# A graph network on one core: order of TensorE's products in the scatter, waits for lookups, start of the scatter and the end in parts

### Which function is being tuned?

```python
h2  = einsum(relu(einsum(x, weight1) + bias1), weight2)      # relations: 8 rows per node
x = layernorm(x + relu(segment_sum(h2[src, rel_type] * norm, dst) + bias2))
a = exp(e - seg_max[dst]) / seg_sum[dst]                     # attention over edges
x = layernorm(x + elu(segment_sum(x[src] * a, dst)))
for _ in range(2): y = segment_sum(dinv[r] * dinv[c] * y[c], r)   # y = x at first
x = layernorm(x + y)
gate = silu(edge_attr @ W1.T + b1) @ W2.T + b2 + adapt(emb[z[src]], emb[z[dst]])
agg  = segment_sum(gate * x[dst] * cw * mj, src) / segment_sum(mj, src)
x = x + layernorm(x + agg) * gamma + beta
x = layernorm(x)                                             # 6250 x 48 out
```

### Which lines change?

On TensorE, each place of the scatter makes the hidden layer and the gate first, then the attention's take, the three counts and the give. The embedding lookups are waited for in chunks of two tiles on three semaphores in turn, and GpSimd starts a chunk's lookups once the chunk three before it is written; before, VectorE waited for 6, 14 and 30 of them. At the start of the scatter stage VectorE lets the queues go before it takes the relations' sums, ScalarE runs one Silu ahead, waits for the fields only before its first copy, and the first layernorm enters the loop at place 4 instead of 0. The end (node tiles 0 to 18, 18 to 36, 36 to 49) runs both layernorms in three interleaved parts with the squares on ScalarE, and each part is stored when it is ready. Parts of the diff that only carry semaphore counts are left out.

```diff
-        EMB_FROM = (0, 6, 20, SLOTS)
+        EMB_AHEAD = 3
+
+        def embs_in(n):
+
+            c = n // CHUNK
+            return (s_embg, s_emb2, s_emb3)[c % EMB_AHEAD], 16 * CHUNK * (c // EMB_AHEAD + 1)
+
+        EMBS_0, EMBS_2 = (16 * CHUNK * len(range(i, CHUNKS, EMB_AHEAD)) for i in (0, 2))
+        assert CHUNK * CHUNKS == SLOTS
         EARLY, REL_CONSTS = 3, 6
 
         PREP_FROM = 8
@@ -470,7 +478,8 @@
         MAX_AT = 12
         COS_AT = max(COUNT_AT) + 1 + 21 // 3
         assert COS_AT < GROUPS_IN
-        NORM_AT = 7
+        FIRST_NORM_AT = 4
+        NORM_AT = FIRST_NORM_AT + 7
...
+        ENDS = ((0, 18), (18, 36), (36, N_BUCKETS))
+        ENDS_ORDER = (0, 1, 2)
...
-            sp.wait_ge(s_tab, 1)
             full = N_NODES // P
-            sp.dma_start(A["out"][0:full * P, :].rearrange("(b p) w -> p b w", p=P), X[:, 0:full, :]).then_inc(s_out, 16)
-            sp.dma_start(A["out"][full * P:N_NODES, :], X[0:N_NODES - full * P, full, :]).then_inc(s_out, 16)
-            sp.wait_ge(s_out, 32)
+            for i, c in enumerate(ENDS_ORDER):
+                a, b = ENDS[c]
+                sp.wait_ge(s_tab, i + 1)
+                sp.dma_start(A["out"][a * P:min(b, full) * P, :].rearrange("(b p) w -> p b w", p=P), X[:, a:min(b, full), :]) \
+                    .then_inc(s_out, 16)
+                if b > full:
+                    sp.dma_start(A["out"][full * P:N_NODES, :], X[0:N_NODES - full * P, full, :]).then_inc(s_out, 16)
+            sp.wait_ge(s_out, 16 * (len(ENDS) + 1))
 
...
-            for done, b0, b1 in zip((s_embg, s_emb2, s_emb3), EMB_FROM, EMB_FROM[1:]):
-                for b in range(b0, b1):
-                    gather_embs(embs0, b, done)
+            for b in range(SLOTS):
+                if b % CHUNK == 0 and b >= EMB_AHEAD * CHUNK:
+                    pool.wait_ge(s_h2, b - EMB_AHEAD * CHUNK + 1)
+                gather_embs(embs0, b, embs_in(b)[0])
...
                 for q in range(PLACES):
+                    if q + 1 < QUADS_IN:
+                        hidden(q + 1, s_attr)
+                    if q < QUADS_IN:
+                        gate(q)
                     for n in steps_at(q):
                         if n < SGROUPS:
                             attend_take(n)
-                        count_cells(3 * (n - 3))
-                    if q + 1 < QUADS_IN:
-                        hidden(q + 1, s_attr)
-                    for n in steps_at(q):
-                        count_cells(3 * (n - 3) + 1)
-                    if q < QUADS_IN:
-                        gate(q)
-                    for n in steps_at(q):
-                        count_cells(3 * (n - 3) + 2)
+                        for u in range(3):
+                            count_cells(3 * (n - 3) + u)
                         if 0 <= n - 3 < SGROUPS:
                             attend_give(n - 3)
...
+                if near and q == 0:
+                    act.wait_ge(s_fields, 1)
...
-                act.wait_ge(s_fields, 1)
+                act.activation(small[:, 1, 0:1], zeros_c[:, 0:1], ACT.Silu)
                 for q in range(PLACES):
...
-                answer("sqrt", small[:, 3, :])
-                answer("sqrt", small[:, 3, :])
+
+                def squares(i, c):
+
+                    a, b = ENDS[c]
+                    act.wait_ge(s_mean, SUPERS + i + 1)
+                    act.activation(Q[:, a:b, :], V[:, a:b, :], ACT.Square).then_inc(s_dev, 1)
+
+                def roots(c):
+
+                    answer("sqrt", small[:, 3, ENDS[c][0]:ENDS[c][1]])
+
+                squares(0, 0)
+                squares(1, 1)
+                roots(0)
+                squares(2, 2)
+                roots(1)
+                squares(3, 0)
+                roots(2)
+                roots(0)
+                squares(4, 1)
+                squares(5, 2)
+                roots(1)
+                roots(2)
...
-                if n in EMB_FROM:
-                    i = EMB_FROM.index(n)
-                    dve.wait_ge((s_embg, s_emb2, s_emb3)[i], 16 * (EMB_FROM[i + 1] - n))
+                if n % CHUNK == 0:
+                    dve.wait_ge(*embs_in(n))
...
             def near_rest():
+                dve.memset(red[:, 1, 0:1, 0], 0.0).then_inc(s_go, 1)
+                bias_rows()
                 relations()
-                bias_rows()
-                dve.tensor_scalar(steep_c[:, :], place_c[:, 0:1], -STEEP, PEAK, ALU.mult, ALU.add)
-                dve.tensor_copy(place_ps, iota[:, 0:P])
-                dve.memset(red[:, 1, 0:1, 0], 0.0).then_inc(s_go, 1)
-                dve.wait_ge(s_go, 1)
                 mult_t = mj_t[:, :]
                 link(dve.tensor_tensor(mult_t, mult_t, cw, ALU.mult))
                 link(dve.tensor_scalar(count_i, dst_i[:, :], P - 1, None, ALU.bitwise_and))
                 dve.tensor_copy(cw, count_i).then_inc(s_fields, 1)
+                dve.tensor_scalar(steep_c[:, :], place_c[:, 0:1], -STEEP, PEAK, ALU.mult, ALU.add)
+                dve.tensor_copy(place_ps, iota[:, 0:P])
                 dve.wait_ge(s_fields, 1)
...
-                queue = [first_norm()]
+                queue = []
                 for q in range(PLACES):
+                    if q == FIRST_NORM_AT:
+                        queue.append(first_norm())
...
-                last_rows()
                 link(dve.tensor_scalar(small[:, 5, :], small[:, 5, :], 1e-8, None, ALU.max))
                 link(dve.reciprocal(small[:, 5, :], small[:, 5, :]))
-                link(dve.tensor_tensor(V[:, :, :], V[:, :, :], bc(small[:, 5, :]), ALU.mult))
-                finish()
+                last_rows()
+
+                def of_end(c):
+
+                    a, b = ENDS[c]
+                    wide = lambda s: s[:, :, None].to_broadcast([P, b - a, FEAT])
+                    return V[:, a:b, :], X[:, a:b, :], Q[:, a:b, :], small[:, 3, a:b], small[:, 5, a:b], wide
+
+                def deviations(c):
+
+                    v, _, _, mean, _, wide = of_end(c)
+                    link(dve.tensor_reduce(mean, v, AX_X, ALU.add))
+                    link(dve.tensor_scalar(mean, mean, 1.0 / FEAT, None, ALU.mult))
+                    dve.tensor_tensor(v, v, wide(mean), ALU.subtract).then_inc(s_mean, 1)
+
+                def summed(c):
+
+                    v, x, _, _, inverse, wide = of_end(c)
+                    link(dve.tensor_tensor(v, v, wide(inverse), ALU.mult))
+                    link(dve.tensor_tensor(v, v, x, ALU.add))
+                    deviations(c)
+
+                def variances(i, c):
+
+                    _, _, q, mean, _, _ = of_end(c)
+                    dve.wait_ge(s_dev, SUPERS + i + 1)
+                    link(dve.tensor_reduce(mean, q, AX_X, ALU.add))
+                    dve.tensor_scalar(mean, mean, 1.0 / FEAT, LN_EPS, ALU.mult, ALU.add).then_inc(s_sq, 1)
+
+                def normed(c, to):
+
+                    v, _, _, mean, _, wide = of_end(c)
+                    asked()
+                    link(dve.reciprocal(mean, mean))
+                    return dve.tensor_tensor(to, v, wide(mean), ALU.mult)
+
+                def shifted_rows(c):
+
+                    v, x, _, _, _, _ = of_end(c)
+                    row = [P, ENDS[c][1] - ENDS[c][0], FEAT]
+                    link(dve.tensor_tensor(v, v, gamma[:, None, :].to_broadcast(row), ALU.mult))
+                    link(dve.tensor_tensor(v, v, beta[:, None, :].to_broadcast(row), ALU.add))
+                    link(dve.tensor_tensor(v, v, x, ALU.add))
+
+                summed(0)
+                summed(1)
+                variances(0, 0)
+                summed(2)
+                variances(1, 1)
+                link(normed(0, of_end(0)[0]))
+                shifted_rows(0)
+                deviations(0)
+                variances(2, 2)
+                link(normed(1, of_end(1)[0]))
+                shifted_rows(1)
+                variances(3, 0)
+                deviations(1)
+                link(normed(2, of_end(2)[0]))
+                normed(0, of_end(0)[1]).then_inc(s_tab, 1)
+                shifted_rows(2)
+                deviations(2)
+                variances(4, 1)
+                normed(1, of_end(1)[1]).then_inc(s_tab, 1)
+                variances(5, 2)
+                normed(2, of_end(2)[1]).then_inc(s_tab, 1)
...
```

More of the change, by code:

```diff
@@ L1082, in _ @@
                 gather(1, x1_table, FEAT, lambda t: meta_b_i[:, t, M_SRC:M_SRC + 1])
-                pool.wait_ge(s_m2, 16 * (SLOTS - EMB_FROM[2]) + 32 * GROUP)
+                pool.wait_ge(s_m2, EMBS_2 + 32 * GROUP)
                 by_s = lambda t: meta_a_i[:, t, R_DST - FEAT:R_DST - FEAT + 1]
@@ L2616, in far_rest @@
                 dve.tensor_tensor(V[:, :, :], X[:, :, :], bc(dinv[:, :]), ALU.mult).then_inc(s_ytab, 1)
-                dve.wait_ge(s_m2, 16 * (SLOTS - EMB_FROM[2]) + 32 * GROUP)
+                dve.wait_ge(s_m2, EMBS_2 + 32 * GROUP)
                 for k in (2, 3):
@@ L2631, in far_rest @@
                 layernorm(X[:, :, :])
```

(4 more changed lines are left out.)

### Where does the old version spend its time?

One profiled execution on the slowest core, in us unless ns is written; L12 is line 12 of the kernel. 1 busy time (PEld: TensorE's weight loads), 2 busy tenths in 40 slices (PEclk: granted clock), 3 DMA queues, 4 the chain that ended last, 5 costly groups with the idle time before them and its releaser, 6 DMA issues.

```text
span 5473.9 us, 122145 instructions
## 1 busy us (share of the span) xinstructions
PE 3559.1 (65%) x46840; PEld 2818.4 (51%) x46841; DVE 4021.2 (73%) x7176; ACT 2629.2 (48%) x5516; POOL 3974.9 (73%) x4023
## 2 busy tenths in 40 slices
PE   8355555555555555347767767677676768988884
PEld 7355555433333333225545555555555568977774
DVE  5554555666666666628878888888888888789998
ACT  2121111111111111226667667676676767888884
POOL 3677777777777777677777777777777764349995
PEclk7555555555555555556666666676666679999997
DMA  5566522232222222124444444444444446878884
GB/s 170 185 205 204 158 58 58 57 69 58 59 60 58 60 58 58 36 44 75 80 76 76 82 79 76 78 79 77 79 77 76 83 88 188 231 197 217 212 213 120
DMA packets 1135473, 576.34 MB, mean 105 GB/s; under 512 B 752580, under 2 KB 1074512, under 8 KB 1134754
## 3 DMA queue, kind: packets, MB, share of 16 engines
q1 hardware_dynamic: 1029985, 457.40, 35.7%
q0 software_dynamic: 104896, 110.96, 9.7%
HBM read 399.84 MB, written 168.16 MB: 104 GB/s over the span
## 4 chain that ended last, share of the span: by engine, by line
POOL 50%; issue 15%; DVE 11%; PE 10%; SPq 6%; DMA 4%; ACT 3%; POOLq 0%; DVEq 0%; ACTq 0%
POOL ring L1025 28%; POOL by_src L1036 13%; PE ps L1591 4%; SPq L850 2%; POOL meta_b L1162 2%; POOL meta_b L1159 2%; DMA meta_a<-in_attrT 2%; DVE dst_i L2761 2%; DVE meta_b L2751 2%; SPq L847 1%; DVE big L2782 1%; DVE meta_b L2992 1%; PE ps L1198 1%; POOL ring L1162 1%; POOL VQ L1162 1%
## 5 line engine op out<-in xcount | busy, mean ns | idle before, releaser
L1036 POOL DMA_INDIRECT by_src<-meta_a,row_src x1612 | 1626.1, 1009 | 533.8 <-issue 480.8
L1025 POOL DMA_INDIRECT ring<-h_table,meta_b x1616 | 1615.9, 1000 | 533.2 <-issue 490.0
L1658 ACT ACTIVATE ring<-ring,meta_b 128x48 f32<-128x48 f32 x1616 | 386.1, 321 | 1728.8 <-DMA ring<-h_table,meta_b 1728.8
L1366 PE MATMUL ps<-ring,WX 128*128 128x48 bf16 x2188 | 417.2, 237 | 898.3 <-DVE row_src L2387 898.3
L1366 PEld LDWEIGHTS ps<-ring,WX 128*128 128x128 bf16 x2188 | 367.3, 168 | 919.1 <-DVE row_src L2387 919.1
L1404 PE MATMUL ps<-meta_a,w1T 40*48 40x256 f32 x806 | 377.9, 564 | 499.3 <-DMA meta_a<-in_attrT 335.5
L2751 DVE TENSOR_TENSOR meta_b<-big,ps 128x1152 bf16<-128x1152 bf16 (+1 forms) x546 | 698.6, 1280 | 0.0
L1496 PE MATMUL ps<-WX,meta_b 128*128 128x49 bf16 (+1 forms) x14742 | 546.1, 195 | 17.8 <-ACT meta_b L1751 9.4
L1496 PEld LDWEIGHTS ps<-WX,meta_b 128*128 128x128 fp8e4 (+1 forms) x14742 | 533.2, 104 | 19.1 <-ACT meta_b L1751 9.7
L2386 DVE TENSOR_TENSOR row_src<-ring 128x384 f32<-128x384 f32 x202 | 112.6, 558 | 583.5 <-ACT ring L1658 582.6
L1544 PE MATMUL ps<-dst_i,meta_b 128*128 128x128 bf16 x2450 | 378.6, 279 | 126.6 <-DVE meta_b L2751 61.8
(11 more groups left out here) (379 smaller groups left out, 8955.0 us busy)
## 6 DMA issues: line engine op xcount, KB each, us to landing
by_src<-default SPq DMA_DIRECT2D x44, 1456.0 KB
meta_a<-by_src SPq DMA_DIRECT2D x229, 234.0 KB, 3.9
rb<-lo_rows SPq DMA_DIRECT2D x202, 256.0 KB
rb<-src_rows SPq DMA_DIRECT2D x273, 144.0 KB
rb<-dst_rows SPq DMA_DIRECT2D x273, 144.0 KB
meta_a<-in_attrT SPq DMA_DIRECT2D x402, 80.0 KB
ring<-h_table,meta_b POOLq DMA_INDIRECT x1616
by_src<-meta_a,row_src POOLq DMA_INDIRECT x1612
```

The lines of the kernel that those rows point to most:

```text
L1025: pool.indirect_dma_start(ring[:, gg % RING, j, 0:width], None, table, bass.IndirectOffsetOnAxis(ap=index(g * GROUP + j), axis=0)) \
L1036: pool.indirect_dma_start(by_src, bass.IndirectOffsetOnAxis(ap=row_src[:, t:t + 1], axis=0), rec[:, q % RECS, j, :], None).then_inc(s_sc[q ...
L1366: mm = pe.matmul(acc_of(FROM[T] + h, FEAT), hot_w[:, g % 2, h, :, j], rows, start=False, stop=False, skip_group_check=True)
L1658: scaled = act.activation(row, row, ACT.Copy, scale=meta_b[:, t, M_NORM:M_NORM + 1])
```

### How fast was the old version?

| what | before |
|---|---|
| time, median of 3 runs | 5474.88 us (5469.04 to 5477.78) |
| profiled execution, its own time | 5475.86 us |
| its span | 5473.9 us |
| GpSimd busy | 3974.9 us, 73% |
| VectorE busy | 4021.2 us, 73% |
| TensorE matmul busy | 3559.1 us, 65% |
| ScalarE busy | 2629.2 us, 48% |

### What was expected?

The prediction took the kernel's middle to be bound by GpSimd's stream of 1612 indirect transfers, about 1.31 us apart. It summed 8 + 8 + 6 + 7 = 29 us, from 5474.9 to about 5446 us, range 5430 to 5466.

### Faster or slower?

Change in run time: +10.9%.

The kernel after takes 6068.78 us (median of 8 runs, 6064.90 to 6076.03), the kernel before 5475.26 us (8 runs): the ratio is 1.1086 with a 95% interval from 1.1073 to 1.1098. I had forecast 5446 us. The change costs 593.5 us.

A forecast was written before the change was run, and what follows sets the result against it.

The forecast's parts named there:

- Moving the gate products ahead: TensorE in the scatter: gate products before the attention's give back part of GpSimd's 23.6 us wait for VectorE's records; 8 us.
- The way to the slower side: Scatter: attention's take behind a gate product awaiting VectorE's record adds 1 us per 273 steps; about 5495 us; slower 0.07.
- The chance of 0.07: The prediction's chance that the changed kernel is slower, against 0.81 for faster and 0.12 for same.
- Lookups in chunks, 8 us: Relation stage: waits by chunks of two end VectorE's 17.2 us wait for thirty lookups; 8 us counted.
- the wait of 17.2 us: Relation stage: VectorE's one wait, taken as for thirty embedding lookups, of which 14.9 us reach TensorE's second product.
- Start of the scatter, 6 us: Between gather and scatter: earlier queue release and early table load leave the chain on VectorE's three edge passes; about 6 us.
- The table load of 1.28 us: Before the first scatter: ScalarE loads Silu's table while the chain waits; loading it early was part of the 6 us.
- End in three parts, 7 us: Kernel's end, sixteen serial passes: squares to ScalarE 5.3 us, earlier output about 4, about 2 back for small instructions; 7 us.
- Storing in parts: Kernel's end: two thirds of the output leaves earlier, gaining about 4 us.
- Moving the squares to ScalarE: Kernel's end: two of sixteen whole passes go to ScalarE beside the others, 5.3 us; smaller instructions cost about 2 back.

### Why was the prediction wrong?

The forecast was 5446 us, 29 us less than before; measured were 6068.8 us, 593.5 us more. The main cause: TensorE's new order in a place of the scatter puts the hidden and the gate product, which hang on ScalarE's Silu of that same place, ahead of the first count, which is what ScalarE needs for its next work. With the old order put back in the kernel after, it took 5467.6 us; with the new order as the only change to the kernel before, 6078.1 us. The order therefore costs 601 us, 2.2 us for each of 273 steps, and the rest of the change wins 8.

| order in a place (h hidden, g gate, T take, c count, G give) | us | ScalarE's wait for counts per quad, us | granted clock |
|---|---|---|---|
| T c h c g c G (old order, other parts of the change kept) | 5467.6 | 1.13 | 0.65 |
| T c c c h g G | 5550.5 | 1.16 | 0.59 |
| T c h g c c G | 5581.4 | 1.52 | 0.61 |
| c h c g c T G | 5744.3 | 1.79 | 0.61 |
| T h g c c c G | 5908.4 | 2.55 | 0.51 |
| h g T c c c G with 15 filler matmuls a step | 5959.1 | 2.78 | 0.74 |
| h g T c c c G (the change) | 6068.8 | 2.95 | 0.50 |

(The last two columns are for 2700 to 4200 us; the wait is divided by a quarter of GpSimd's transfers there. With the take behind all counts, as in the fourth row, the next place's counts also wait for VectorE: 234.5 us there instead of 36.6.)

The step that makes the difference is the first count's move across the gates: 327 us for it alone, with take and gates where they were, the rise of the clock from 0.51 to 0.61 included. The trace shows how: the first count comes 3.1 us after the hidden product starts, ScalarE stands idle 3.4 us, and then TensorE waits while ScalarE works off three copies and two passes of 1.25 us, with one bank for all counts. The records for GpSimd come out of this loop, so GpSimd, which sent a transfer every 1.31 us, waits 703 us for them instead of 53.

Point by point:

- **"Moving the gate products ahead can give back part of 23.6 us and no more; 8 us."** This step failed. GpSimd's small wait was read as the room for gain, and the loss had no term, as if the loop behind the ring of eight records kept its speed. GpSimd needs 5.2 us for a quad. Before, the shortest places with a step took 4.7 us and those without one 2.1; with two places in three holding a step, that is an estimate of 3.8 us a quad, so the loop had 1.4 us to spare. After, they take 8.1 and 2.2 us, by the same estimate 6.1 us a quad: the order used up the reserve and went 0.9 us beyond it, some 360 us over 403 quads. A ring cannot make up for a producer that is slower in the mean. The rest of the 600 us is not taken apart by a run; what fits is that TensorE waits 0.85 us a quad for late loads of the attributes, about as before (0.88), but with no reserve left to absorb it.
- **The way to the slower side** named the right part of the change and the wrong loop. It had VectorE's attention late because the take waits behind a gate, 1 us for each of 273 steps, and it let most of this be absorbed: 5495 us. VectorE did wait for the take's products, 311 us from 2700 to 4200 us, where it had not before. With the take alone back ahead of the gates this wait fell to 84 us, and the kernel still took 5908.4 us, so the move of the take accounts for 160 us of the 601 there. The engine to look at was ScalarE: 341 us busy in 500 looked harmless, but that is a sum over work in a fixed order, released piece by piece by TensorE. The chance of 0.07 was far too low.
- **The clock** had no term. The low clock of 0.50 took a share: filler products in TensorE's pauses lifted it to about 0.75, and the kernel took 5959.1 us, 110 less. The Trainium skill ("Perfetto Trace Analysis", section "Matmul Optimizations") says that TensorE "dynamically scales power based on utilization" and wants matmuls back to back. The traces agree in that the clock rose when TensorE's pauses were filled (0.50 without the filler, 0.73 to 0.76 with it). By that rule putting the hidden and the gate product together would have been good; here the clock fell from 0.67 to 0.50 with the new order, and TensorE was busy 986 us from 2700 to 4200 us instead of 1050.
- **Lookups in chunks, 8 us:** failed. The forecast took the wait of 17.2 us for the one for thirty lookups. It is VectorE's first wait, for six, and ends at 21.8 us of the kernel; the wait for thirty does not show up at all. Nor was it shown that 14.9 us of it reach TensorE: that row is the sum of seven waits, the longest 4.6 us. With chunks of two the first wait was 5.3 us shorter, but VectorE then waited for the table's stores until 28.9 us instead of 29.1 (10.8 us of such waits in all instead of 7.0), and the first gather, which needs the whole table, started at 167.5 us instead of 167.4.
- **Start of the scatter, 6 us:** right at this place. The wait ahead of the first scatter fell by 5.6 us, and the chain hung on VectorE's three passes as forecast. The table load of 1.28 us was one term of it; the Trainium skill ("ScalarE activation tables: per-element evaluation and per-set limits", section "What a function is on this engine") gives 1283 ns for one, as this trace shows. Not all of it lasted: with the old order put back, the first scatter started 4.7 us earlier than before and the last one 1.9 us earlier, in one trace of each.
- **End in three parts, 7 us:** it gave 5.7 us, but not by the forecast terms. Storing in parts gave 4.7 us (forecast 4). Moving the squares to ScalarE was to give 5.3 us less 2 for the smaller instructions; from the last sum to the end of the last pass only 1.0 us was gained, and 0.7 of that is two small instructions that now run ahead of the last sum. So the smaller pieces cost about 5 us, not 2: nearly all that the squares saved. The fifteen whole passes of before had been counted as sixteen, which changes no term.

The other three parts were to win 21 us; with the old order put back they won 7.9 (interval about 3 to 13).

What stays open: the last 83 and 114 us, of the counts in one block and of the gates side by side, were only measured and not taken apart. Nor does the sum of pieces have to hold in another order of moving them, and each order also brings its own clock. What the late loads of the attributes cost with the hidden product first was separated by no run: TensorE waits 183 us for them from 2700 to 4200 us, 250 us before, nearly the same per quad.

### What carries over to other kernels?

In an in-order queue the question is not which product is wanted most, but which other engine stands idle until a product comes: first issue what gives the other engine long work and needs nothing from it, then what hangs on its answer. When a bound engine is fed through a ring, compute the producer's loop for one turn in both orders, hop by hop, and compare it with the turn of the bound engine. How little the bound engine waits (here 23.6 us in 2110) does not tell how much reserve the loop has: here it was about 1.4 us of 5.2, and the new order took 2.3. A reorder that can win 20 us and touches a loop of 273 turns needs that count before it is forecast as harmless.

### What did the runs show of the hardware?

Fifteen small matmuls a step, whose results nobody reads, moved the granted clock of this stage from 0.50 to about 0.75 and shortened the kernel by 110 us. The products took less time at the upper level: one hidden product of 256 columns in fp32 took 0.41 us in the kernel with the filler instead of 0.66, and the shortest places with a step 6.6 us instead of 8.1. One product of about 0.5 us, moved ahead of two others in TensorE's queue, was worth 327 us.
